# Two float16 parts instead of three bfloat16 parts, and heads in pairs on the two halves of TensorE's rows

### What does this kernel compute?

```python
    def _L0_attn_b_ref(x, Wqkv, Wo):
        b, L, D = (2, 512, 256)
        H = 16
        DH = D // H
...
        b, l, d = x.shape
        qkv = (x @ Wqkv).reshape(b, l, 3, H, DH)
        q, k, v = (qkv[:, :, 0], qkv[:, :, 1], qkv[:, :, 2])
        cos, sin = rope_tables(l, DH)
...
        q = q * cos + rotate_half(q) * sin
        k = k * cos + rotate_half(k) * sin
        scale = DH ** (-0.5)
        scores = jnp.einsum('bqhd,bkhd->bhqk', q, k) * scale
        attn = jax.nn.softmax(scores, axis=-1)
        out = jnp.einsum('bhqk,bkhd->bqhd', attn, v)
        out = out.reshape(b, l, d)
        return out @ Wo
...
    x = x + _L0_attn_a_ref(_layernorm(x, axis=-1), L0_attn_a_w_qkv, L0_attn_a_w_out, L0_attn_a_pos_bias, L0_attn_a_scale_embed, L0_attn_a_if_gain)
    x = x + _L0_ffn_ref(_layernorm(x, axis=-1), L0_ffn_W1, L0_ffn_b1, L0_ffn_W2, L0_ffn_b2)
    x = x + _L0_attn_b_ref(_layernorm(x, axis=-1), L0_attn_b_Wqkv, L0_attn_b_Wo)
    x = x + _L0_ffn_ref(_layernorm(x, axis=-1), L0_ffn_W1, L0_ffn_b1, L0_ffn_W2, L0_ffn_b2)
```

### What does the change do?

Queries and keys are cut into two float16 parts, and a score stacks three products (48 rows) and two rows for the negative maximum, 50 rows in all. Rows 0 to 63 of the operands hold the even heads of a group, rows 64 to 127 the odd ones. So that the parts lie within float16's range, the columns of the projection are multiplied by a power of two worked out from their norm, once, and the exponential undoes it with a scale read from a 128x1 column in place of a constant. A maxima unit is one quarter of the keys for two heads in place of half of the keys for one. In the full attention the loops of TensorE and GpSimd are written out, the weighing of a tile comes two tiles behind its scores in place of one, and stands between the second and the third score of a tile. The rope's third part falls away, and with it one copy on ScalarE and one subtraction on VectorE for each quarter of a chunk. Several buffers have new places, among them those of the final stage.

```diff
...
-PARTS = 3
+PARTS = 2
...
-Q_STACK = [0, 0, 0, 1, 1, 2]
-K_STACK = [0, 1, 2, 0, 1, 0]
-KROWS = 6 * HD
+Q_STACK = [0, 0, 1]
+K_STACK = [0, 1, 0]
+KROWS = len(Q_STACK) * HD
+SROWS = KROWS + PARTS
+HALF_ROWS = P // 2
+PAIRS = GRP // 2
+TOP = 2.0 ** 14
+UNIT = 2.0 ** 15
+EXPONENT = 0x7F800000
...
+def negative_maxima(dve, A, mx, step, taken):
+    nm, nmp = A["nm"][:, :].rearrange("p (t m) -> p t m", t=2), A["nmp"]
+    dve.tensor_reduce(nm, mx[:, :, :, :], AX_X, ALU.max, negate=True).then_inc(step, 1)
+    dve.wait_ge(step, taken + 1)
+    dve.tensor_scalar(nmp[:, 0, :, 0, :], nm, 1.0 / UNIT, None, ALU.mult).then_inc(step, 1)
+    dve.wait_ge(step, taken + 2)
+    dve.scalar_tensor_tensor(out=nmp[:, 0, :, 1, :], in0=nm, scalar=1.0 / UNIT, in1=nmp[:, 0, :, 0, :],
+                             op0=ALU.mult, op1=ALU.subtract).then_inc(step, 1)
...
+            return x, u % 2, u // (2 * NCH), u // 2 % NCH
...
             def ahead(u):
-                x, head, tile, kc = ahead_place(u)
+                x, t, m, kc = ahead_place(u)
+                pair, tile = m // TILES, m % TILES
+                rows = slice(HALF_ROWS * t, HALF_ROWS * t + KROWS)
                 if u == 0:
                     pe.wait_ge(ahead_ld, 16 * 18)
                     pe.wait_ge(sc_sb, NG * 6)
                     pe.wait_ge(prod_d_ready, NG * N_DVE)
                     pe.wait_ge(q_sb, NG * 2)
                 need(pe, ahead_read, u - 2)
-                pe.matmul(PS[:, AHEAD_BANKS[u % 3], :], qs[0:KROWS, x, head, tile * P:(tile + 1) * P],
-                          ks[0:KROWS, 0, head, kc * CH:(kc + 1) * CH], start=True, stop=True).then_inc(ahead_ps, 1)
+                pe.matmul(PS[:, AHEAD_BANKS[u % 3], :], qs[rows, x, pair, tile * P:(tile + 1) * P],
+                          ks[rows, 0, pair, kc * CH:(kc + 1) * CH], start=True, stop=True).then_inc(ahead_ps, 1)
...
+                elif what == "norm" and i == 0:
+                    act.wait_ge(late_ld, 32)
+                    for m in range(2):
+                        squares = a0[:, 4 * m:4 * m + 4, :].rearrange("p h t -> p (h t)").rearrange("p (k n) -> p k n", k=KC)
+                        act.activation(squares, wqkv_b[:, :, m * C:(m + 1) * C], ACT.Square,
+                                       accum_out=nrm[:, m:m + 1]).then_inc(nrm_sb, 1)
+                elif what == "norm":
+                    act.wait_ge(nrm_ps, 1)
+                    act.activation(bound[:, :], PS[:, L_BANK, 0:2], ACT.Sqrt, scale=float(C * C)).then_inc(bound_sb, 1)
...
-                elif what == "rest":
-                    act.wait_ge(rope_rest, j * 4 + i + 1)
-                    act.copy(parts(j, i)[:, 1, :], rope_q[:, i % 2, :]).then_inc(rope_low, 1)
...
+                elif what == "norm":
+                    def after(n):
+                        dve.wait_ge(factor_step, n)
+                    dve.wait_ge(bound_sb, 1)
+                    dve.tensor_scalar(bound[:, :], bound[:, :], 2.0 ** -40, 2.0 ** 60, ALU.max, ALU.min).then_inc(factor_step, 1)
+                    after(1)
+                    power = bound[:, :].bitcast(U32)
+                    dve.tensor_scalar(power, power, EXPONENT, None, ALU.bitwise_and).then_inc(factor_step, 1)
+                    after(2)
+                    dve.tensor_scalar(bound[:, :], bound[:, :], 1.0 / TOP, None, ALU.mult).then_inc(factor_step, 1)
+                    after(3)
+                    dve.reciprocal(factor[:, :], bound[:, :]).then_inc(factor_step, 1)
+                    after(4)
+                    dve.tensor_tensor(both[:, :], factor[:, 0:1], factor[:, 1:2], ALU.mult).then_inc(factor_step, 1)
+                    after(5)
+                    dve.tensor_scalar(both[:, :], both[:, :], HD ** 0.5, None, ALU.mult).then_inc(factor_step, 1)
+                    after(6)
+                    dve.reciprocal(escale[:, :], both[:, :]).then_inc(factor_step, 1)
+                    for m in range(2):
+                        columns = wqkv_b[:, :, m * C:(m + 1) * C]
+                        dve.tensor_scalar(columns, columns, factor[:, m:m + 1], None, ALU.mult).then_inc(scaled, 1)
...
-                    dve.tensor_tensor(rope_q[:, i % 2, :], rope_q[:, i % 2, :], parts(j, i)[:, 0, :], ALU.subtract).then_inc(rope_rest, 1)
-                elif what == "last":
-                    dve.wait_ge(rope_low, j * 4 + i + 1)
-                    dve.tensor_tensor(parts(j, i)[:, 2, :], rope_q[:, i % 2, :], parts(j, i)[:, 1, :],
+                    dve.tensor_tensor(parts(j, i)[:, 1, :], rope_q[:, i % 2, :], parts(j, i)[:, 0, :],
                                       ALU.subtract).then_inc(qparts_ready, 1)
...
+    rooms = [A["ks"][:, 0:HG - 1, :, :].rearrange("p g a t -> p (g a t)").bitcast(F32),
+             A["qs"][:, 0:(HG - 1) * NCH, :, :].rearrange("p n a t -> p (n a t)").bitcast(F32)]
+    F.update((n, [own[n][:, c] for c in range(NG)]) for n in own)
+    weights, inverses = KC * C, KC * CH
+    F["mtc"], F["inv"] = [], []
     for c in range(NG):
-        for n in ("xc", "oT", "mtc"):
-            width = C if n == "mtc" else CH
-            F[n].append(own[n][:, c] if c < EARLY else place(c % 2, KC * width).rearrange("p (k t) -> p k t", k=KC))
-        F["total"].append(own["total"][:, c] if c < EARLY else place(c % 2, P))
-        F["inv"].append(place(c % 2, KC * CH).rearrange("p (k t) -> p k t", k=KC))
-    F["bcc"] = [own["bcc"][:, c] for c in range(NG)]
+        first = c // 2 * (weights + inverses)
+        place = rooms[c % 2][:, first:first + weights + inverses]
+        F["mtc"].append(place[:, 0:weights].rearrange("p (k t) -> p k t", k=KC))
+        F["inv"].append(place[:, weights:].rearrange("p (k t) -> p k t", k=KC))
...
-    HALVES = 2
-    MAXU = GRP * TILES * HALVES
+    MAXU = MAXIMA * NCH
     PER_TILE = MAXU // KT
     AHEAD = 6
     CARRY = AHEAD * PER_TILE
     ROWS_AT = GRP * (KT - AHEAD) + 6
     SCORES = KT * GRP
     SB = 3
-    FILL_AFTER = (0, 2)
+    LAG = 2
     QK_LOADS = 16 * 6 * (1 + NCH)
+    NEG = 16 * 2
...
-        ks, qs, mx1, nm, nmr, nmp, nmt, identb = (A[n] for n in ("ks", "qs", "mx1", "nm", "nmr", "nmp", "nmt", "identb"))
+        ks, qs, mx, nmp, nmt, identb, escale = (A[n] for n in ("ks", "qs", "mx1", "nmp", "nmt", "identb", "escale"))
         ps_s = ctx.enter_context(nc.psum_tensor("ps_s", [P, SB, CH], F32))
-        ps_m = ctx.enter_context(nc.psum_tensor("ps_m", [P, 2, 2 * CH], F32))
+        ps_m = ctx.enter_context(nc.psum_tensor("ps_m", [P, 2, 2, CH], F32))
...
-            return u // (TILES * HALVES), u // HALVES % TILES, u % HALVES
+            return u // (TILES * NCH), u // NCH % TILES, u % NCH
...
+            def load_qk(G):
+                b, g = G // HG, G % HG
+                for i in range(len(Q_STACK)):
+                    for t in range(2):
+                        heads = slice(g * GRP + t, (g + 1) * GRP, 2)
+                        rows = half(t, HD * i, HD * (i + 1))
+                        pool.dma_start(ks[rows, g, :, :], D["k_d"][K_STACK[i], :, heads, b * T + CH:b * T + CH + T]).then_inc(qk_ld, 16)
+                        for n in range(NCH):
+                            pool.dma_start(qs[rows, g * NCH + n, :, :],
+                                           D["q_d"][Q_STACK[i], :, heads, b * T + (1 + n) * CH:b * T + (2 + n) * CH]).then_inc(qk_ld, 16)
                 pool.wait_ge(qk_ld, G * QK_LOADS)
...
-            def max_unit(u, taken, nq, nslot):
-                if not isinstance(taken, int) or taken >= 2:
-                    pe.wait_ge(m_read, taken - 1)
-                j, qt, half = unit_place(u)
-                for kc in range(2):
-                    c0 = (2 * half + kc) * CH
-                    mm = pe.matmul(ps_m[:, u % 2, kc * CH:(kc + 1) * CH],
-                                   qs[0:KROWS, bass.ds(nq, 1), j, qt * P:(qt + 1) * P].rearrange("p a t -> p (a t)"),
-                                   ks[0:KROWS, bass.ds(nslot, 1), j, c0:c0 + CH].rearrange("p a t -> p (a t)"),
-                                   start=True, stop=True)
+            def max_unit(u, taken, q, slot):
+                pe.wait_ge(m_read, taken - 1)
+                pair, tile, quarter = unit_place(u)
+                for t in range(2):
+                    rows = half(t, 0, KROWS)
+                    mm = pe.matmul(ps_m[:, u % 2, t, :], qs[rows, q, pair, tile * P:(tile + 1) * P],
+                                   ks[rows, slot, pair, quarter * CH:(quarter + 1) * CH], start=True, stop=True)
                 mm.then_inc(m_ps, 1)
...
-                pe.matmul(ps_s[:, op % SB, :],
-                          ks[0:KROWS + PARTS, bass.ds(slot, 1), j, kt * P:(kt + 1) * P].rearrange("p a t -> p (a t)"),
-                          qs[0:KROWS + PARTS, bass.ds(q, 1), j, :].rearrange("p a t -> p (a t)"),
+                rows = half(j % 2, 0, SROWS)
+                pe.matmul(ps_s[:, op % SB, :], ks[rows, slot, j // 2, kt * P:(kt + 1) * P], qs[rows, q, j // 2, :],
```

(170 more changed lines are left out.)

183 lines of the change are left out of this document (79 added, 104 removed).

### What does the profiler show before the change?

The page is one execution under the profiler, slowest core; times in us unless marked ns, Lnnn a source line. Parts: engine busy times, 40 slices in busy tenths (PEclk is TensorE's granted clock), DMA queues, the critical chain, the costliest instruction groups (busy, mean ns, idle before and its releaser), DMA issues. The chain is left out here.

```text
span 2386.1 us, 48158 instructions
## 1 busy us (share of the span) xinstructions
PE 2279.3 (96%) x14400; PEld 858.3 (36%) x14400; DVE 1923.3 (81%) x2283; ACT 1562.7 (65%) x3606; POOL 778.6 (33%) x1019
## 2 busy tenths in 40 slices
PE   7899999999978699999999999999999999999988
PEld 5344545545434222333333333333333333333233
DVE  4787998999868588888888888888888888888546
ACT  0356666766633277777777777777777777777831
POOL 2699999999941142020020020020000000051200
PEclk9999999999988699999999999999999999999999
DMA  8365666675674295040050050050000000030221
GB/s 283 105 144 120 151 143 166 145 174 122 156 158 104 81 108 72 18 60 3 12 66 3 12 65 4 11 64 5 6 17 5 3 20 4 4 111 25 75 94 53
DMA packets 235187, 177.17 MB, mean 74 GB/s; under 512 B 153286, under 2 KB 204822, under 8 KB 235078
## 3 DMA queue, kind: packets, MB, share of 16 engines
q1 hardware_dynamic: 199132, 113.20, 20.2%
q0 software_dynamic: 16480, 43.52, 11.5%
q10 hardware_dynamic: 19472, 19.12, 2.5%
HBM read 110.29 MB, written 48.31 MB: 66 GB/s over the span
## 5 line engine op out<-in xcount | busy, mean ns | idle before, releaser
L1359 ACT ACTIVATE pr<-ps_s 128x512 f32<-128x512 f32 x2048 | 1114.3, 598 | 333.3 <-PE ps_s L1286 309.1
L1373 DVE TENSOR_REDUCE mx<-ps_m 128x1 f32<-128x1024 f32 x980 | 1154.2, 1219 | 218.5 <-PE ps_m L1257 212.4
L1286 PE MATMUL ps_s<-qs,ks 99*128 (+1 forms) x2048 | 701.9, 382 | 22.2 <-SPq L1158 12.9
L1257 PE MATMUL ps_m<-ks,qs 96*128 (+1 forms) x1960 | 585.9, 379 | 0.3 <-issue 0.2
L1295 PE MATMUL ps_o<-pr,vg 128*32 128x512 f32 x4096 | 545.5, 605 | 0.2
L557 POOL TENSOR_TENSOR qs<-ks 128x512 f32<-128x512 f32 x336 | 420.0, 1283 | 71.3 <-ACT ks L807 51.2
L1286 PEld LDWEIGHTS ps_s<-qs,ks 99*128 (+1 forms) x2048 | 195.5, 96 | 655.1 <-issue 425.6
L1200 POOL DMA_DIRECT2D vg<-vb_d x24 | 19.7, 820 | 1152.1 <-PE ps_o L1295 1075.8
L1257 PEld LDWEIGHTS ps_m<-ks,qs 96*128 (+1 forms) x1960 | 190.0, 98 | 173.7 <-issue 10.2
L882 DVE TENSOR_TENSOR ks<-PSa,ks 128x512 f32<-128x512 f32 x368 | 234.2, 678 | 13.5 <-PE PSa L648 11.6
L648 PE MATMUL PSa<-ks,sj 128*32 128x512 f32 x736 | 195.1, 603 | 9.4 <-POOL qs L557 4.8
(11 more groups left out here) (190 smaller groups left out, 2005.9 us busy)
## 6 DMA issues: line engine op xcount, KB each, us to landing
qs<-skew SPq DMA_DIRECT2D x128, 208.0 KB, 4.2
ks<-k_d POOLq DMA_DIRECT2D x48, 256.0 KB, 9.2
qs<-q_d POOLq DMA_DIRECT2D x180, 64.0 KB, 9.0
skew<-attn SPq DMA_DIRECT2D x64, 164.0 KB, 4.3
tail_room<-in_W SPq DMA_DIRECT2D x32, 256.0 KB, 3.4
tail_room<-in_W2T SPq DMA_DIRECT2D x32, 256.0 KB, 4.3
vb_d<-vb SPq DMA_DIRECT2D x8, 1024.0 KB, 6.2
qs<-ks SPq DMA_DIRECT2D x26, 256.0 KB, 6.4
```

Source lines behind the costliest of these rows:

```text
L1257: mm = pe.matmul(ps_m[:, u % 2, kc * CH:(kc + 1) * CH], qs[0:KROWS, bass.ds(nq, 1), j, qt * P:(qt + 1) * P].rearrange("p a t -> p (a t)"), ...
L1286: pe.matmul(ps_s[:, op % SB, :], ks[0:KROWS + PARTS, bass.ds(slot, 1), j, kt * P:(kt + 1) * P].rearrange("p a t -> p (a t)"), qs[0:KROWS + ...
L1359: act.activation(pr[:, kt % 4, j, :], ps_s[:, op % SB, :], ACT.Exp, scale=HD ** -0.5).then_inc(p_ready, 1)
L1373: dve.tensor_reduce(mx[:, j * TILES + qt, half:half + 1], ps_m[:, u % 2, :], AX_X, ALU.max).then_inc(m_read, 1)
```

### How fast was the old version?

| what | before |
| --- | --- |
| time, median of 3 runs | 2386.79 us (2386.57 to 2387.79) |
| span of the profiled execution | 2386.1 us |
| TensorE busy | 2279.3 us (96%) |
| VectorE busy | 1923.3 us (81%) |
| ScalarE busy | 1562.7 us (65%) |
| GpSimd busy | 778.6 us (33%) |
| local stage with its hand-over | up to about 830 us |
| full attention | about 830 to 2290 us |
| final stage | about 2290 to 2386 us |

### Did it help?

The kernel now needs 4.7% less time.

The kernel after the change took 2273.62 us (median of 4 runs, 2270.66 to 2284.64), beside 2386.68 us before (4 runs, 2380.55 to 2387.79). The ratio is 0.9534, with a 95% interval of 0.9508 to 0.9561: 4.7% faster. The forecast was 2223 us, so the change won some 50 us less than forecast.

A forecast was written before the change was run, and what follows sets the result against it. VectorE and ScalarE, 38.2 us an iteration each, were to bound the kernel; about 2 us between them made 40.5. 31 iterations saving 5.2 us (161 us), the hand-over's 6, less the norm's 3, gave 2223 us, range 2180 to 2300.

The forecast's parts named there:

- neighbouring matmuls on different halves of the rows run at the same time: Full attention: if neighbouring matmuls on different halves stream together, TensorE stops being the limit; if not, nothing much is gained.
- TensorE's need for a tile: Full attention, one key tile: five matmul passes, 1.15 us, plus 1.00 us of weighing make 2.15 us.
- four exponentials take 2.06 us: ScalarE in the full attention: its four exponentials for a key tile take 2.06 us.
- VectorE's maxima: VectorE in the full attention: reductions stay 1.18 us each; with small operations, some 38.2 us an iteration.
- ScalarE's exponentials with their wait for the weighing: ScalarE in the full attention: 2.06 us of exponentials plus 0.33 idle, 2.39 us a tile, 38.2 us an iteration.
- their coupling: Full attention: two close limits, with three score banks and two maxima slots between, add about 2 us an iteration.
- the way to slower: Full attention: a waiting TensorE loses its clock, granted 0.74, 2.9 us a tile, about 2410 us; slower had chance 0.07.
- The hand-over: Before the full attention: dropped rope steps and smaller loads give perhaps 6 us; the norm's small chain costs 3.

### Why was the prediction right, and 50 us too hopeful?

The forecast said 2223 us and 2180 to 2300; measured were 2273.6, inside the range and clearly faster.

**The main cause, as forecast: neighbouring matmuls on different halves of the rows run at the same time.** Each of the 30 middle iterations of the full attention fell from 45.7 to 41.4 us. Together they gained 128 us, more than the 113 us that the kernel gained net, as other stretches lost some. With everything else as after the change, but matmuls that span both halves and so can't overlap, a key tile (128 keys) took 2.84 us, exactly as before, an iteration 46.0 us (45.4 before, counted the same way over 31), and the kernel 2434.9 us. The new order of the instructions, the lag of two tiles, float16 and the written-out loops bring nothing by themselves; whether the overlap would pay as much without them is not shown.

**TensorE's need for a tile, forecast as 2.15 us in five passes: not visible, and a little high.** The forecast paired the first two scores of a tile with each other, each two maxima matmuls with each other, and left the last two scores alone. The timeline shows each maxima matmul start within 0.01 us of another matmul, also beside those two scores: 1507.32 and 1507.33, 1507.55 and 1507.56, two at 1507.91. The two scores ahead of a weighing start 0.35 us apart, since the second waits for an exponential. If they shared a pass too, four passes of about 0.22 us and 1.00 us of weighing would be enough, 1.9 us; that is an estimate. It decided nothing, as another engine was the limit by then.

**The term that was mis-sized: ScalarE, "four exponentials take 2.06 us".** It was read from the kernel before, where the scale was a constant, although the change itself said that the scale would come from a column. With the column an exponential is 690 ns long in place of 598 and costs 0.608 us of ScalarE's time in place of 0.545 (753.1/1238 against 610.6/1120), four of them 2.43. That made ScalarE the limit: its exponentials follow each other without a gap in the timeline, 2.48 us a tile, and where TensorE was given maxima to compute that VectorE didn't read, a tile took 2.48 us all the same. With the constant put back alone, the exponential was 603 ns, VectorE was busy for 288.53 of 300 us, an iteration took 39.9 us and the kernel 2217.3 us. The forecast had been 38.2 us for each of two limits, VectorE's maxima and ScalarE's exponentials with their wait for the weighing, and about 2 for their coupling, 40.5. So with the constant scale that sum held, and with the column ScalarE had gone past it. An iteration of 41.4 in place of 40.5, 30 times, and the way to the first copy cost about 28 us of the forecast.

The Trainium skill, page "ScalarE: Activation LUTs", under what a table load costs, says that each operand given as a 128x1 pointer adds about 93 ns to an activation. This case agrees: 690 - 598 = 92 ns after the change, and 688 - 598 = 90 ns in the kernel before with only the column added, which took 0.2% longer.

**The clock: named as the way to slower, and it came true in one place.** The forecast's way to slower put a loss of clock on all of the full attention, 2410 us. In its long middle the clock stayed at 1.00 with TensorE busy for 285.34 of 300 us. In the last iteration, which has no maxima, it fell to 0.50, a tile took 3.79 us, and the iteration 56.0 us in place of the 37.0 of the kernel before, which the sum had silently kept: 19 us. Filling that stretch with matmuls whose results nobody reads gave 17 us back.

**The hand-over, forecast as 3 us shorter: it was 4.5 us longer.** The dropped rope steps are really gone, but TensorE's granted clock between 700 and 860 us was 0.73 and 0.72 in the two halves of this stretch where it had been 0.82 and 0.80, and the last layer norm ended 8 us later. Maxima matmuls of 48 rows replace those of 96 there, one at a time. The kernel after the change and its four variants, all with 48 rows there, agree with each other, 0.62 to 0.66 between 724 and 800 us, and so do the kernel before and its variant with 96 rows, 0.79 and 0.81. That these rows cost the clock, as they did in the full attention with all matmuls on one half, is still an inference; no run took this stretch alone.

The pieces add up: 28 from the iterations, 19 from the last one, 7.5 from the hand-over, less 3.4 in the final stage, make some 51 us, about the 50.6 us by which the forecast was too low. Why the final stage was 3.4 us shorter was not looked into.

### What carries over to other kernels?

Small contractions that fill at most half of TensorE's rows can be put on two halves and run at the same time; but work out the next limit with the instructions as they will be after the change, operands included, because a slack engine's extra 90 ns cost nothing until it is the limit (0.2% in the kernel before; after the change the kernel with the constant was 56 us faster, a part of it by the clock in the last iteration). Look at the ends of a pipelined stage by themselves: where one kind of work runs out, the clock can fall and cost half an iteration. And when an experiment takes one thing away, look at the granted clock before its time is believed.

### What did the runs show of the hardware?

- The busy share alone does not tell which clock TensorE is granted. With all scores and maxima on one half of the rows (up to 50 rows, no overlap) it was busy for 300 of 300 us and was granted 0.50, all through the full attention (3655 us). The same schedule with 114 rows was busy for 296.86 of 300 and was granted 1.00, and with two matmuls of 50 rows at a time 285.34 of 300 and 1.00. The Trainium skill, page "TensorE: Matmul & The Clock Gate", under what is actually happening, says that "the default state is throttled, and activity releases the throttle"; with everything on one half TensorE never rested and the throttle was not released, so here the measurement decides. What makes the difference between these runs none of them shows. Nor is it shown why the clock held in the last iteration of the kernel with the constant scale, where TensorE was busy for 15.62 and 15.75 of 20 us in two stretches and still had 1.00 in the profiled execution.
- A matmul of 50 rows costs as much as one of 99: both are 0.38 us long and start 0.22 us apart at the full clock, 0.44 at the low one (3.52 us for eight). Fewer rows bring nothing until a second matmul uses the others.
- Each half of the rows goes through its own matmuls by itself. The scores and maxima behind a weighing begin in pairs 0.01 us apart (1507.32 and 1507.33; 1507.55, the other of the two maxima matmuls, and 1507.56). In the written order they are half 0, 0, 1, 1. The trace's records don't name the half, but they say which matmul raises a semaphore, and of two maxima matmuls that is the second, half 1. It starts first, 0.22 us ahead of the other, in 490 of the 980 units after the change; in the runs on one half and across both halves it never does. The semaphore still goes up 0.02 us behind the end of the later of the two, in each of the 490, so a wait for it covers both.
